# Prefix products of the carried state as split fp32r products

### What does this kernel compute?

```python
xBC = silu(causal_conv4(proj[..., INTER:INTER + CONV]) + conv_b)
hs, Bm, Cm = split(xBC)
Ldec = jnp.exp(cum[:, :, :, None, :] - cum[:, :, None, :, :])      # lower triangle
scores = jnp.einsum('bcihn,bcjhn->bcijh', Cc, Bc) * Ldec * dtc[:, :, None, :, :]
y_intra = jnp.einsum('bcijh,bcjhp->bcihp', scores, xc)
dlast = jnp.exp(cum[:, :, -1:, :] - cum)
states = jnp.einsum('bcjh,bcjhn,bcjhp->bchpn', dtc * dlast, Bc, xc)
# scan over chunks: s = cdec * s + states; prev is s before each chunk
y_inter = jnp.einsum('bcihn,bchpn->bcihp', Cc * jnp.exp(cum)[..., None], prev)
y = (y_intra + y_inter).reshape(b, l, H, P) + Dp[None, None, :, None] * x
```

### What does the change do?

The new tile `Br` holds the high and low halves of the two prefix chunks of B's transpose, made once a group (`hi_bt` on ScalarE, `lo_bt` on VectorE); `xr` holds those of the scaled x of the duo's prefix, made in each of steps 2 to 30 (`hi_xs`, `lo_xs`). In these 29 steps `carry` sums the prefix by six fp32r products (high x high, high x low, low x high for each of two chunks) where it had two fp32 ones; the third product, for the first body chunk, stays as it was. In VectorE's list `advance` now stands between the two convolutions of x and no longer behind them. Semaphores `xr_hi`, `xr_lo`, `br_hi` and `br_lo` are new.

```diff
@@ -84,6 +84,8 @@
         BT = sb("BT", [P, SEQ])
         CT = sb("CT", [P, 2, BODY])
         Bt = sb("Bt", [P, 2, CH - 1, P])
+        Br = sb("Br", [P, 2, 2, PC, P], F32R)
+        xr = sb("xr", [P, 2, PC, 2 * P], F32R)
         Gm = sb("Gm", [P, 2, BC, P])
 
         conv = sb("conv", [P, 2, 2, SEQ])
@@ -174,6 +176,14 @@
                 "f_idx idx_ok ex_ok f_w low_ok lowT_ok fo_ok fo_scaled f_done").split())
 
         STEPS = range(ND + 1)
+
+
+        def is_split(d):
+            return 2 <= d <= ND - 2
+
+        def br_of(k):
+            g = k // DPG + 1 if k > 1 else 0
+            return g if k == 1 or k % DPG == DPG - 1 and g < GROUPS else None
 
         def is_duo(d):
             return 0 <= d < ND
@@ -518,9 +528,19 @@
                     pe.wait_ge(xs_ok, 2 * d + 2)
                     bank_free(("st", d))
                     bank = bank_of["st", d]
-                    for c in range(PC):
-                        pe.matmul(bank[:, 0:2 * P], Bt[:, g % 2, c, :], xs[:, d % 2, c, :],
-                                  start=(c == 0), stop=(c == PC - 1))
+                    if is_split(d):
+                        pe.wait_ge(br_lo, g + 1)
+                        pe.wait_ge(xr_lo, d - 1)
+                        m = 0
+                        for c in range(PC):
+                            for bl, xl in ((0, 0), (0, 1), (1, 0)):
+                                pe.matmul(bank[:, 0:2 * P], Br[:, g % 2, bl, c, :], xr[:, xl, c, :],
+                                          start=(m == 0), stop=(m == 3 * PC - 1))
+                                m += 1
+                    else:
+                        for c in range(PC):
+                            pe.matmul(bank[:, 0:2 * P], Bt[:, g % 2, c, :], xs[:, d % 2, c, :],
+                                      start=(c == 0), stop=(c == PC - 1))
                     if d < ND - 1:
                         pe.wait_ge(xw_ok, d + 1)
                     else:
@@ -903,6 +923,17 @@
                     else:
                         act.wait_ge(last_g, 1)
 
+                def hi_bt(g):
+                    act.wait_ge(bt_ok, g + 1)
+                    if g >= 2:
+                        act.wait_ge(item, item_at["st", DPG * (g - 1) - 1] + 1)
+                    act.activation(Br[:, g % 2, 0, :, :], Bt[:, g % 2, 0:PC, :], ACT.Copy).then_inc(br_hi, 1)
+
+                def hi_xs(d):
+                    act.wait_ge(xs_ok, 2 * d + 2)
+                    act.wait_ge(item, item_at["st", d - 1] + 1)
+                    act.activation(xr[:, 0, :, :], xs[:, d % 2, 0:PC, :], ACT.Copy).then_inc(xr_hi, 1)
+
                 def hi(d):
                     act.wait_ge(g_ok, d + 1)
                     if d >= 2:
@@ -1049,6 +1080,8 @@
                         silu_c(score_of(k))
                     lag(k + 1)
                     hi_o(k)
+                    if br_of(k) is not None:
+                        hi_bt(br_of(k))
                     silu_x(k + 1)
                     silu_gate(k + 1)
                     if is_duo(k + 2):
@@ -1060,7 +1093,11 @@
                         first_tap("c", bc_of(k))
                     if score_of(k) is not None:
                         copy_bt(score_of(k))
+                    if is_split(k + 1) and bc_of(k) is None:
+                        hi_xs(k + 1)
                     decay(k + 1)
+                    if is_split(k + 1) and bc_of(k) is not None:
+                        hi_xs(k + 1)
 
                 k = ND - 2
                 hi_o(k)
@@ -1166,6 +1203,16 @@
                                       bank_of["t", q][:, :].rearrange("p (c h x) -> p c h x", c=CH, h=2),
                                       scale[:, 2 * q:2 * q + 2, :].rearrange("p h c -> p c h").unsqueeze(3)
                                       .broadcast_to([P, CH, 2, HD]), ALU.mult).then_inc(xs_ok, 1)
+
+                def lo_bt(g):
+                    dve.wait_ge(br_hi, g + 1)
+                    dve.tensor_tensor(Br[:, g % 2, 1, :, :], Bt[:, g % 2, 0:PC, :], Br[:, g % 2, 0, :, :].bitcast(F32),
+                                      ALU.subtract).then_inc(br_lo, 1)
+
+                def lo_xs(d):
+                    dve.wait_ge(xr_hi, d - 1)
+                    dve.tensor_tensor(xr[:, 1, :, :], xs[:, d % 2, 0:PC, :], xr[:, 0, :, :].bitcast(F32), ALU.subtract
+                                      ).then_inc(xr_lo, 1)
 
                 def weigh_last():
 
@@ -1421,19 +1468,24 @@
                         convolve("x", 3)
                     if k == 1:
                         convolve("x", 4)
+                    if is_split(k) and bc_of(k - 1) is None:
+                        lo_xs(k)
                     scores(k)
+                    if is_split(k) and bc_of(k - 1) is not None:
+                        lo_xs(k)
                     if k > 1:
                         convolve("x", 2 * k + 2)
+                    advance(k)
+                    if k > 0:
                         convolve("x", 2 * k + 3)
-                    advance(k)
-                    if k == 1:
-                        convolve("x", 5)
                     if g is not None and bc_of(k) is None:
                         for c in range(BC):
                             accumulate(g, c)
                     if k > 0:
                         lo_o(2 * k)
                         lo_o(2 * k + 1)
+                    if br_of(k) is not None:
+                        lo_bt(br_of(k))
                     if score_of(k) is not None:
                         mask_score(score_of(k))
                     if g is not None and bc_of(k) is not None:
```

More of the change, by code:

```diff
@@ L162, in layer @@
         wb_in, wb_hi, wb_lo = (sem(n) for n in "wb_in wb_hi wb_lo".split())
-        (i_stat, i_var, i_step, i_rstd, x_norm, x_hi, x_copy, x_lo, z_ok, soft, soft_e, soft_ln, a_exp, dt_ok, fall_ok,
+        (i_stat, i_var, i_step, i_rstd, x_norm, x_hi, x_copy, x_lo, xr_hi, xr_lo, br_hi, br_lo, z_ok, soft, soft_e, soft_ln, a_exp, dt_ok, fall_ok,
          scale_ok, cum_ok, neg_ok, cumT_ok, ecT_ok) = (
             sem(n) for n in (
-                "i_stat i_var i_step i_rstd x_norm x_hi x_copy x_lo z_ok soft soft_e soft_ln a_exp dt_ok "
+                "i_stat i_var i_step i_rstd x_norm x_hi x_copy x_lo xr_hi xr_lo br_hi br_lo z_ok soft soft_e soft_ln a_exp dt_ok "
                 "fall_ok scale_ok cum_ok neg_ok cumT_ok ecT_ok").split())
```

### What does the profiler show before the change?

How to read it: one execution, slowest core, us unless ns; L and a number is a source line. 1 busy time by engine, 2 the same in 40 slices (tenths; PEclk the granted TensorE clock), 3 DMA queues, 4 the chain that set the end, 5 groups by cost and what they waited for, 6 DMA issues and landing times.

```text
span 589.3 us, 10293 instructions; the slowest of 8 cores (588.3 to 589.3 us)
## 1 busy us (share of the span) xinstructions
PE 572.9 (97%) x3624; PEld 494.6 (84%) x3624; DVE 443.7 (75%) x694; ACT 476.1 (81%) x781; POOL 386.4 (66%) x268
## 2 busy tenths in 40 slices
PE   7999999999999999999999999999999999999885
PEld 6788788888888888888888888888888888888773
DVE  5978767787777967788666967779666967677776
ACT  4799798896889788896889888896899878888701
POOL 3336657786677657787577657796577767776641
PEclk9999999999999999999999999999999999999979
DMA  7786835565376635646555644574566544532020
GB/s 181 229 203 181 214 91 176 143 162 155 119 162 161 182 92 161 154 157 161 134 159 162 133 136 136 152 159 161 150 142 144 172 146 128 157 127 73 1 55 36
DMA packets 27602, 84.70 MB, mean 144 GB/s; under 512 B 3616, under 2 KB 4384, under 8 KB 27424
## 3 DMA queue, kind: packets, MB, share of 16 engines
q1 hardware_dynamic: 27552, 84.06, 52.6%
HBM read 83.26 MB, written 0.79 MB: 143 GB/s over the span
## 4 chain that ended last, share of the span: by engine, by line
PE 89%; ACT 4%; DVE 4%; issue 1%; POOL 1%; DMA 1%; POOLq 0%; DVEq 0%; ACTq 0%
PE pA L468 48%; PE pO L567 14%; PE pY L539 5%; PE pA L511 5%; PE pA L522 5%; PE pI L552 4%; PE pA L528 2%; PE pO L468 1%; PE pI L710 1%; PE pO L585 1%; DVE conv_b L1128 1%; ACT S L850 1%; PE pA L619 1%; ACT L822 1%; DMA xin<-in_x 1%
## 5 line engine op out<-in xcount | busy, mean ns | idle before, releaser
L468 PE MATMUL pA<-xT,Wc 128*128 128x256 f32 (+2 forms) x1692 | 320.0, 342 | 0.8 <-DVE conv_b L1128 0.8
L468 PEld LDWEIGHTS pA<-xT,Wc 128*128 128x128 f32 x1692 | 261.5, 188 | 40.0 <-issue 5.1
L1522 POOL TENSOR_TENSOR Wc<-raw,Wc 128x1024 fp32r<-128x1024 f32 x70 | 167.6, 2400 | 142.4 <-ACT Wc L871 131.6
L1128 DVE SCALAR_TENSOR_TENSOR conv<-pA,par,conv 128x511 f32<-128x511 f32 x186 | 137.6, 746 | 9.6 <-ACT conv L815 5.1
L1100 DVE SCALAR_TENSOR_TENSOR Wo<-raw,par,Wo 128x512 fp32r<-128x512 f32 x64 | 62.1, 1008 | 60.6 <-ACT Wo L890 60.6
L567 PE MATMUL pO<-Wo,gT 128*128 128x512 f32 x372 | 94.0, 401 | 0.0
L815 ACT ACTIVATE conv<-pA,par 128x512 f32<-128x512 f32 x62 | 48.0, 774 | 53.1 <-PE pA L468 53.1
L567 PEld LDWEIGHTS pO<-Wo,gT 128*128 128x128 f32 x372 | 67.9, 189 | 14.2
L850 ACT ACTIVATE S<-S,neg 128x128 f32<-128x128 f32 x256 | 78.0, 391 | 0.0
L1156 DVE TENSOR_TENSOR S<-S,Gm 128x1024 f32<-128x1024 f32 x32 | 48.5, 1515 | 34.7 <-ACT S L856 34.6
L871 ACT ACTIVATE Wc<-raw 128x1024 fp32r<-128x1024 f32 x71 | 73.8, 1049 | 0.4 <-DMA raw<-in_wc 0.4
(11 more groups left out here) (175 smaller groups left out, 704.7 us busy)
## 6 DMA issues: line engine op xcount, KB each, us to landing
raw<-in_wc SPq DMA_DIRECT2D x71, 512.0 KB, 5.1
raw<-in_wo SPq DMA_DIRECT2D x32, 512.0 KB, 4.8
S<-scratch_cum SPq DMA_DIRECT2D x32, 512.0 KB, 6.3
ecb<-scratch_ec SPq DMA_DIRECT2D x64, 128.0 KB, 6.4
xin<-in_x SPq DMA_DIRECT2D x4, 256.0 KB, 4.1
raw<-in_base SPq DMA_DIRECT2D x1, 1024.0 KB, 6.4
raw<-in_wc SPq DMA_DIRECT2D x2, 256.0 KB, 8.7
out<-acc SPq DMA_DIRECT2D x2, 256.0 KB, 2.1
```

Of the source, the lines that this page charges most:

```text
L468: mm = pe.matmul(dst, Wc[:, w % NW, wl, part, k, :], xT[:, xl, k, first:end], start=(m == 0), stop=(m == 3 * KT - 1))
L1128: ins = dve.scalar_tensor_tensor(out=dst[:, skip:], in0=bank_of[kind, q][:, halo + skip - s:halo + width - s], scalar=tap_of(kind, q, TAPS ...
L1522: pool.tensor_tensor(Wc[:, w % NW, 1, :, :, :].rearrange("p t k c -> p (t k c)"), raw[:, n % NRAW, :, :].rearrange("p t c -> p (t c)"), Wc ...
```

### How fast was the old version?

| | before |
|---|---|
| median of 3 runs (lowest to highest) | 590.74 us (590.58 to 642.65) |
| time of the profiled execution | 591.0 us |
| its span, slowest core (core 6) | 589.3 us |
| TensorE busy | 572.9 us, 97% |
| TensorE weight loads | 494.6 us, 84% |
| VectorE busy | 443.7 us, 75% |
| ScalarE busy | 476.1 us, 81% |
| GpSimd busy | 386.4 us, 66% |
| chain that ended last | PE 89%, ACT 4%, DVE 4%, issue 1%, POOL 1%, DMA 1% |
| granted TensorE clock, cores | 0.990 to 0.995 |

### Did it help?

Change in run time: +1.5%.

The changed kernel takes 600.0 us (median) against 590.7 us: 1.5% slower, ratio 1.0152 with a 95% interval of 1.0137 to 1.0166. Some executions of either kernel ran slow on one die at a lower granted clock (up to 644.5 us after, 642.7 us before); the times compared here are of the others.

The account below looks back on a forecast made before the run. The prediction took TensorE, busy for 97% of the span, to bound the kernel. From 590.7 us it took 3.2 us for shorter products and added 1.2 us of stalls, giving 588.7 us, range 585.0 to 594.0.

Parts of the forecast that it names:

- TensorE as the bound: Whole kernel: TensorE is busy for 97% of the span and makes up 89% of the chain of waits.
- The gain of the products: Six fp32r products for two fp32 ones in each of 29 steps: 0.11 us saved a step, 3.2 us in all.
- ScalarE's copy of x: Added in every step, ahead of the exponential: 0.62 us, fits an ordinary step, makes the scores about 0.7 us later.
- The subtraction at about 0.7 us: Added on VectorE: about 0.7 us, fits an ordinary step where VectorE waits for the decay factors.
- With nothing to spare: Steps projecting B and C: VectorE's idle 1.64 and 0.82 us before conv_b just cover the subtraction and late scores.
- 0.2 us of stall in each of seven steps: Steps projecting the next group's B and C: projections wait for VectorE some 0.2 us each, 1 us in all.
- The term of 1.2 us for these stalls: Loss added in the sum, 1.2 us, where the stalls in seven steps were put at 1 us in all.
- Advancing the state earlier frees nothing: Moving the state's advance earlier in VectorE's list frees nothing that TensorE waits for much; no time given.
- The strongest way to the other side: VectorE 0.7 us late in all 29 steps, TensorE waits: about 608 us; chance of slower by over 2%: 0.06.

### Why was the prediction wrong: the subtraction and GpSimd held each other up?

The change made the kernel 1.5% slower, 600.0 us against 590.7 us, where 588.7 us with a range of 585.0 to 594.0 was forecast. The main cause is the VectorE subtraction that makes the low half of x in each of 29 steps. It reads SBUF while GpSimd does too, so the two engines take turns and both get later, and in the steps that project B and C VectorE then comes too late for TensorE. With that subtraction alone left out the kernel took 589.95 us. With two VectorE operations of 1.37 us together in its place, which read PSUM, it took 589.75 us; with one operation of 1.19 us that reads SBUF, 593.69 us. The granted clock was the same before and after, 0.99 to 1.00. That the time stayed within 2% of before, as forecast, is luck: 1.2 us of losses were counted, and 13.7 us came.

- **TensorE as the bound: right before the change.** In the two undisturbed steps of each group the shorter products show whole, as 0.17 and 0.18 us a step. After it the chain of waits was 48% TensorE, where it had been 89%.
- **The gain of the products: right, a little small.** 0.11 us a step was forecast, 3.2 us in all; six fp32r products took 0.71 us for 0.86, which is 0.15 us a step or 4.4 us.
- **ScalarE's copy of x, 0.62 us: right in size, and of little cost.** It took 0.63 us. With the copy in place and the subtraction left out, the scores were still 0.8 us later than before in the steps with B and C, and only 1.5 us of loss in the whole kernel had no other name. The kernel without the copy does not price it: it took 603.87 us, more and not less. There the product of the scores came earlier and held back GpSimd's product of y and yi (median 2.28 us for 1.30), and ScalarE waited 8.6 us for GpSimd where it had waited 2.5.
- **The subtraction at about 0.7 us: the step that failed.** It took 1.50 us in the mean, 0.96 to 1.79. The 0.7 us is right for the operation alone: in the kernel with the state advanced behind both convolutions it took 0.69 us where it began as one of GpSimd's operations ended and just ahead of the next (which then took 1.14 us for 0.62). In the changed kernel all 29 began under an operation of GpSimd and ended 0.55 us behind its end. The sum took one duration for an operation whose duration depends on its neighbour, and counted nothing for what it does to that neighbour. The profile before had the sign of it: one line's Wo subtraction took 0.92 us each in an ordinary step and 1.48 us each beside GpSimd's weight subtractions, with 0.75 us as the median; and the scores' product 1.23 to 2.05 us for one shape.
- **"With nothing to spare" ahead of conv_b (the convolution of B), and 0.2 us of stall in each of seven steps: the place was right, the size was not.** Before, conv_b ended 0.23 us ahead of the projection that needs its bank, and where TensorE waits for it the projection starts 0.14 us behind its end, so about 0.1 us was to spare, an estimate from these two. (The 0.8 us that TensorE waited for conv_b before was one wait, in the first group.) The stretch that ends in the step behind B and C became 1.20 us longer with products 0.15 us shorter, so 1.35 us of stall in each of six groups, and 0.7 us in the first. In one such group its parts are 0.3 us for the accumulation of the output, 0.60 us for conv_b and 0.37 us for the late half of x. VectorE's own idle time did absorb the subtraction and the late scores: it began its pair of Wo subtractions only 0.14 us later than before. But GpSimd began its double Wc subtraction 0.89 us late, partly since its xw, which follows the subtraction of x, took 1.08 us for 0.62, partly since it had started xw 0.42 us later. So Wc lay longer beside VectorE's Wo pair, which took 3.73 us for 2.96. The idle time was counted on one engine, and the delay came through another.
- **The term of 1.2 us for these stalls** does not follow from the 0.2 us: seven times 0.2 us is 1.4, the stall was put at 1, and the sum took 1.2. That does not matter beside the 13.7 us that TensorE lost. Without the subtraction the stretches with B and C still lost about 1 us: 0.11 us in each of six groups and 0.3 us in the first, where the step ahead also makes halves of B. So the term was about right for what is left when the subtraction costs nothing.
- **The halves of B: not in the sum.** They are made once a group, by 0.40 us of ScalarE ahead of the SiLU of x, which TensorE's next transposes wait for, and 0.41 us of VectorE. Made for two groups only, they gave back 2.1 us, 0.34 us in each of six groups. This is the second cause; that it is the copy rather than VectorE's part is read from what TensorE waits for.
- **"Advancing the state earlier frees nothing": wrong in the changed kernel.** Put back behind both convolutions, the kernel took 602.01 us, and TensorE waited 8.3 us for the state. Before the change it waited 0.4 us for it; the move is worth up to about 2 us once VectorE is late.
- **The strongest way to the other side** was forecast as 0.7 us of lateness in every step, 608 us. The side was right and the engine too, but two of four steps lost nothing, and in the others the wait was for conv_b, the accumulation, the half of x and the SiLU, hardly for the scores.

The sum of the runs: 590.7 less 4.4 for the products makes 586.3; the halves of B add 2.1; the kernel without the subtraction took 589.95, which leaves 1.5 us; the subtraction adds the 10 us up to 600.0. Of the 1.5 us about 1 lies in the stretches with B and C, as said; whether it comes from ScalarE's copy, from the earlier advance of the state or, in the first group, from the halves of B no run shows.

How the two engines hold each other up can be read from one meeting in the changed kernel. GpSimd's Wc subtraction ended at 324.07; VectorE's subtraction, begun at 323.08, ended at 324.62, which is 0.55 us later; GpSimd's xw, begun at 324.03, ended at 325.11, which is 0.49 us behind that. By themselves the two take 0.69 and 0.62 us. They ran in turn. This agrees with the Trainium skill, "SBUF — State Buffer", section "Who interferes with whom", which says that a VectorE instruction with two SBUF inputs contends with a GpSimd instruction that reads SBUF. The same section says that `tensor_scalar` can enter a mode that contends as well. Here the one with an SBUF input took 0.70 to 1.52 us for one shape and ended 0.28 us behind GpSimd's operation each time, the one with a PSUM input took 0.67 to 0.68 us. In what mode it ran no trace shows.

### What carries over to other kernels?

Where VectorE and GpSimd both work from SBUF, price a new operation on either by its duration beside the other, and count what it adds to the other's list; the spread of one line's durations for one shape is the sign. Idle time of one engine does not cover what arrives late through another. A saving on the bounding engine is kept only in steps where its helpers have room: look at the tightest step of a period, with all small extras in it, and not at an ordinary one.

### What did the runs show of the hardware?

- The subtraction of 128x512 on VectorE, from two SBUF tiles, took 0.69 us where it started between two GpSimd operations, and up to 2.35 us where it began straight behind the scaling of x. Begun under a GpSimd operation, it ended 0.54 to 0.56 us behind that operation's end, in all 29 cases of the changed kernel and in all 29 of the one without the copy.
- GpSimd's xw of 128x256, which takes 0.62 us by itself, ended 0.48 to 0.49 us behind the subtraction when it came second.
- Two VectorE operations of the same shape that read PSUM took 0.68 and 0.69 us wherever they fell, within 0.02 us, though they wrote SBUF.
- An operation with one SBUF input is not safe from it: 0.70 to 1.52 us, ended 0.28 to 0.29 us behind GpSimd's operation in all 29 cases.
- Six fp32r products with 256 columns took 0.71 us in a row, 0.118 us each; an fp32 product with 256 columns took 0.43 us. At a granted clock of 0.99 to 1.00 the three split products thus cost 0.83 of the one that they replace.
